# Four graph layers on one core: the last two row tiles of a layer in groups of one, a new order of work at a layer's end, and layer 0's one-hot blocks made by TensorE and ScalarE

### What is the reference?

```python
h = relu(layernorm(x)); x = x + layer0(h, adj)   # GAT, 4 heads, elu behind it
h = relu(layernorm(x)); x = x + layer1(h, adj)   # h@W + softmax(leaky(s1_i + s2_j)) @ h, 1 head
h = relu(layernorm(x)); x = x + layer2(h, adj)   # GAT, 4 heads
h = relu(layernorm(x)); x = x + layer3(h, adj)   # masked attention, softmax(q k / 8), 4 heads
```

### What was edited?

Groups 0 to 14 stay pairs of row tiles; tiles 30 and 31 become groups 15 and 16 of one tile each, in all layers, so that a layer has 17 groups. The order in which the engines do the work from group 13 on is new. In layer 0 the one-hot blocks are made as in layer 3: TensorE multiplies ST with the identity into PSUM bank 1, ScalarE copies to S. The ramp that VectorE compares with is then written at the start of layer 1. The rest of the diff (semaphore counts, slices by group size) follows from this.

```diff
+    def tiles(self, n):
+        return (2 * n, 2 * n + 1) if n < 15 else (n + 15,)
+    def group(self, t):
+        return t // 2 if t < 30 else t - 15
...
     def vec_weigh(self, e, L, t):
...
         for u in range(3):
             k0, k1 = 4 * u, min(4 * u + 4, KT)
-            if L.n < 3:
+            if L.n == 2:
                 self.vec_onehot(e, L, 3 * (T * L.n + t) + u)
...
-    def act_stage(self, e, t):
+    def act_stage(self, e, L, t):
+        for U in range(3 * (T * L.n + t), 3 * (T * L.n + t) + 3):
             many, _ = self.many(U)
...
+            e.activation(self.S[:, U % 4, 0:many, :].rearrange("p i n -> p (i n)"),
+                         self.bank(7 if L.n else 1, 0, P * many), ACT.Copy).then_inc(self.S_ok)
...
     def act_layer(self, e, L, lo, hi):
...
             if L.n == 0:
+                self.act_stage(e, L, 2 * n)
                 self.act_exp_elu(e, 2 * n)
-            if 0 < n < 15:
+            if n:
                 self.act_hidden(e, l, n - 1)
...
+            if L.n == 0:
+                self.act_stage(e, L, 2 * n + 1)
+            if n:
                 self.act_turned(e, l, n - 1)
...
+            self.act_exp(e, L, n + 1)
             if L.n == 0:
                 self.act_exp_elu(e, 2 * n + 1)
             self.act_root(e, l, n)
...
+        self.act_hidden(e, l, 13)
...
+        self.act_turned(e, l, 13)
+        self.act_rows(e, l, 13)
...
+        if L.n == 0:
+            self.act_stage(e, L, 28)
+            self.act_stage(e, L, 29)
+            self.act_exp_elu(e, 28)
+            self.act_exp_elu(e, 29)
+        self.act_root(e, l, 14)
+        self.act_exp_table(e)
+        self.act_hidden(e, l, 14)
+        self.act_turned(e, l, 14)
+        self.act_exp(e, L, 15)
+        self.act_rows(e, l, 14)
...
+        if L.n == 0:
+            self.act_stage(e, L, 30)
+            self.act_exp_elu(e, 30)
+        self.act_exp(e, L, 16)
...
+        self.act_root(e, l, 15)
+        if L.n == 0:
+            self.act_stage(e, L, 31)
+        self.act_hidden(e, l, 15)
+        self.act_turned(e, l, 15)
+        if L.n == 0:
+            self.act_exp_elu(e, 31)
+        self.act_root(e, l, 16)
+        self.act_rows(e, l, 15)
+        self.act_hidden(e, l, 16)
+        self.act_turned(e, l, 16)
+        self.act_rows(e, l, 16)
...
     def vec_layer(self, e, L, lo, hi):
...
+        self.vec_norm(e, l, 13)
...
+        self.vec_spread(e, L, 14)
+        self.vec_done(e, L, 28)
+        self.vec_done(e, L, 29)
+        self.vec_var(e, l, 14)
+        own(e, 12)
+        self.vec_norm(e, l, 14)
+        self.vec_scores(e, L, 15)
+        self.vec_shift(e, L, 15)
...
+        self.vec_spread(e, L, 15)
+        own(e, 13)
+        self.vec_scores(e, L, 16)
...
+        self.vec_shift(e, L, 16)
+        self.vec_done(e, L, 30)
+        self.vec_var(e, l, 15)
+        self.vec_spread(e, L, 16)
+        self.vec_norm(e, l, 15)
...
+        self.vec_done(e, L, 31)
+        self.vec_var(e, l, 16)
+        self.vec_norm(e, l, 16)
...
     def pe_layer(self, e, L, lo, hi):
...
+            self.pe_expand(e, L, n + 1)
+            self.pe_tile(e, L, 2 * n)
+            if n:
+                self.pe_hidden(e, l, n - 1)
+            self.pe_turn(e, L, n + 1)
+            self.pe_tile(e, L, 2 * n + 1)
+            self.pe_turn_back(e, L, n + 1)
+            if n:
+                self.pe_table(e, l, n - 1)
...
+        if L.n == 3:
+            self.pe_last_group(e, L, 14)
+            self.pe_turn(e, L, 16)
+            self.pe_tile(e, L, 30)
...
+        self.pe_expand(e, L, 15)
+        self.pe_hidden(e, l, 13)
+        self.pe_table(e, l, 13)
+        self.pe_tile(e, L, 28)
+        self.pe_tile(e, L, 29)
+        self.pe_turn(e, L, 15)
+        self.pe_hidden(e, l, 14)
+        self.pe_turn_back(e, L, 15)
+        self.pe_expand(e, L, 16)
+        self.pe_table(e, l, 14)
+        self.pe_tile(e, L, 30)
+        self.pe_turn(e, L, 16)
+        self.pe_turn_back(e, L, 16)
+        self.pe_tile(e, L, 31)
+        self.pe_hidden(e, l, 15)
+        self.pe_project(e, l, 15)
+        self.pe_hidden(e, l, 16)
...
+        self.pe_table(e, l, 16)
...
+    def pe_tile(self, e, L, t):
+        U = 3 * (T * L.n + t)
+        staged = L.n in (0, 3)
+        if staged:
+            self.pe_stage(e, L, U)
         for i in range(3):
+            if staged and i < 2:
+                self.pe_stage(e, L, U + i + 1)
             self.pe_add(e, L, U + i)
```

More of the change, by code:

```diff
@@ L574, in pair_p @@
     def pair_p(self, L, n):
-        return self.rows(L, 2 * n, 2)[:, :, :, self.pcols(L)].rearrange("p t k h -> p k t h")
+        t = self.tiles(n)
+        return self.rows(L, t[0], len(t))[:, :, :, self.pcols(L)].rearrange("p t k h -> p k t h")
     def tile_p(self, L, t):
@@ L834, in act_root @@
     def act_root(self, e, l, m):
-        st = self.stat
-        e.wait_ge(self.var_ok, 16 * l - 8 + m + 1)
-        e.activation(st[:, 18:20], st[:, 16:18], ACT.Sqrt).then_inc(self.rooted)
+        st, t = self.stat, self.tiles(m)
+        a, b = t[0] % 2, t[-1] % 2 + 1
+        e.wait_ge(self.var_ok, self.norms(l, m) + 1)
+        e.activation(st[:, 18 + a:18 + b], st[:, 16 + a:16 + b], ACT.Sqrt).then_inc(self.rooted)
     def act_hidden(self, e, l, m):
         st = self.stat
-        e.wait_ge(self.normed, 16 * l - 8 + m + 1)
+        e.wait_ge(self.normed, self.norms(l, m) + 1)
         if l == 1:
             if m >= 2:
-                e.wait_ge(self.tab_out[m % 2], self.stored(1, m - 2))
-                e.wait_ge(self.si_ok, 16 + m - 1)
-        else:
-            e.wait_ge(self.turned, 16 * l + m)
-        for j in range(2):
-            t = 2 * m + j
+                old = self.group(self.tiles(m)[0] - 4)
+                e.wait_ge(self.tab_out[old % 2], self.stored(1, old))
+                e.wait_ge(self.si_ok, self.units(1, m - 1))
+        else:
+            e.wait_ge(self.turned, self.units(l, m))
+        for t in self.tiles(m):
+            j = t % 2
             h = self.tbt[:, t % 4, 0:D] if l == 1 else self.hb[:, j, :]
@@ L867, in act_rows @@
         cols = D + 2 * H
+        tiles = (2 * m, 2 * m + 1) if l == 0 else self.tiles(m)
         if l == 3:
-            for j in range(2):
-                t = 2 * m + j
-                kv = self.tb[:, 512 * j:512 * j + 512]
+            for t in tiles:
+                kv = self.tb[:, 512 * (t % 2):512 * (t % 2) + 512]
                 e.wait_ge(self.projected, T * 3 + t + 1)
-                e.wait_ge(self.tab_out[j], 16 * (24 + t // 2))
+                if t >= 2:
+                    e.wait_ge(self.tab_out[t % 2], self.stored(3, t - 2))
+                else:
+                    e.wait_ge(self.tab_out[0], self.stored(2, 16))
+                    e.wait_ge(self.tab_out[1], self.stored(2, 15))
                 e.activation(kv, self.bank(7), ACT.Copy).then_inc(self.tabbed)
@@ L876, in act_rows @@
                 e.dma_start(self.tab_d[3][P * t:P * t + P, :], kv, allow_slow_non_contiguous=True
-                            ).then_inc(self.tab_out[j], 16)
+                            ).then_inc(self.tab_out[t % 2], 16)
             return
[L879 to L883, removed]
+        if m >= 2:
+            if l != 1:
+                old = m - 2 if l == 0 else self.group(tiles[0] - 4)
+                e.wait_ge(self.tab_out[old % 2], self.stored(l, old))
+            e.wait_ge(self.si_ok, self.units(l, m - 1))
+        for t in tiles:
             e.wait_ge(self.projected, T * l + t + 1)
             if l == 1:
-                e.activation(self.hw(m)[:, j, :], self.bank(7, 0, D), ACT.Copy)
+                e.activation(self.hw(m)[:, t % 2, :], self.bank(7, 0, D), ACT.Copy)
                 e.activation(self.tbt[:, t % 4, D:cols], self.bank(7, D, 2 * H), ACT.Copy).then_inc(self.tabbed)
@@ L941, in act_exp @@
             return
-        to = self.p_bank(L)
+        to = self.p_bank(L, n)
         if n:
-            e.wait_ge(self.weighed, 96 * max(L.n - 1, 0) + 6 * n)
+            e.wait_ge(self.weighed, 96 * max(L.n - 1, 0) + 3 * tiles[0])
         e.activation(to[:, 0:5], pt[:, 0:5, 0], ACT.Exp)
@@ L947, in act_exp @@
         if L.n == 3:
-            for t in range(2):
-                to = self.tile_p(L, 2 * n + t)
+            for t in range(c):
+                to = self.tile_p(L, tiles[t])
                 e.activation(to[:, 0:5], pt[:, 0:5, 0, t], ACT.Exp)
@@ L1051, in vec_var @@
     def vec_var(self, e, l, m):
-        st, vs = self.stat, self.vs
+        st, vs, t = self.stat, self.vs, self.tiles(m)
         mv = st[:, 12:16].rearrange("p (j s) -> p j s", j=2)
+        a, b = t[0] % 2, t[-1] % 2 + 1
         e.wait_ge(self.v, vs.n)
-        for j in range(2):
+        for j in range(a, b):
             e.bn_aggr(mv[:, j, :], st[:, 6 * j:6 * j + 6]).then_inc(self.v)
@@ L1333, in vec_dots @@
     def vec_dots(self, e, t):
-        L = LAYERS[3]
-        sc = self.sc[:].rearrange("p (k t h) -> p k t h", k=KT, t=2)
-        if t >= 2:
```

(136 more changed lines are left out.)

438 lines of the change are left out of this document (220 added, 218 removed).

### What does the profiler show before the change?

One profiled execution on the slowest core, in us unless ns is written; L12 is line 12 of the kernel. 1 busy time (PEld: TensorE's weight loads), 2 busy tenths in 40 slices (PEclk: granted clock), 3 DMA queues, 4 the chain that ended last, 5 costly groups with the idle time before them and its releaser, 6 DMA issues. The chain is left out here.

```text
span 2178.3 us, 24682 instructions
## 1 busy us (share of the span) xinstructions
PE 1396.4 (64%) x8310; PEld 1020.9 (47%) x8310; DVE 1550.3 (71%) x3408; ACT 577.3 (27%) x1038; POOL 1292.4 (59%) x1299
## 2 busy tenths in 40 slices
PE   3655233677677626666767447777887477777776
PEld 2434222455555414444555235555555265665555
DVE  3778897888888735555565256777776388888887
ACT  6777350222222201222222102322222011111111
POOL 0000077777776057777776277777772577777771
PEclk9985556877778858887788568988899789988998
DMA  9997034444444034444443244444542677777771
GB/s 374 405 368 254 14 99 115 112 120 117 116 116 107 15 92 107 113 114 112 114 112 100 58 106 128 138 138 135 139 137 86 189 224 228 219 215 212 214 214 57
DMA packets 151027, 328.57 MB, mean 151 GB/s; under 512 B 31210, under 2 KB 62832, under 8 KB 150896
## 3 DMA queue, kind: packets, MB, share of 16 engines
q0 software_dynamic: 71680, 213.24, 36.2%
q1 hardware_dynamic: 61552, 92.57, 11.8%
q10 hardware_dynamic: 17664, 21.12, 2.8%
HBM read 294.93 MB, written 31.90 MB: 150 GB/s over the span
## 5 line engine op out<-in xcount | busy, mean ns | idle before, releaser
L749 POOL DMA_INDIRECT s_gb<-s_tab,s_ji x1280 | 1288.2, 1006 | 591.9 <-issue 385.0
L1691 PE MATMUL ps<-s_gb,s_S 128*128 128x260 f32 (+1 forms) x2560 | 702.8, 435 | 30.1 <-DVE s_gb L1428 23.2
L1691 PEld LDWEIGHTS ps<-s_gb,s_S 128*128 128x128 f32 x2560 | 551.2, 222 | 131.3 <-DVE s_gb L1428 26.0
L1428 DVE TENSOR_TENSOR s_gb<-s_gb,ps 128x1024 f32<-128x1024 f32 (+1 forms) x288 | 290.7, 1032 | 1.2 <-ACT ps L946 1.2
L1607 PE MATMUL ps<-s_wx,s_hT 128*128 128x264 f32 (+2 forms) x512 | 222.8, 570 | 85.3 <-ACT s_tb L887 44.3
L1656 PE MATMUL ps<-s_ident,s_sc 128*16 128x128 f32 (+1 forms) x384 | 78.1, 362 | 226.5 <-DVE s_sc L1327 225.7
L1645 PE MATMUL ps<-s_qs,s_ST 128*128 128x256 bf16 x960 | 154.5, 324 | 44.7 <-DVE s_tmp L1348 29.9
L1607 PEld LDWEIGHTS ps<-s_wx,s_hT 128*128 128x128 f32 x512 | 111.0, 240 | 147.9 <-ACT s_tb L887 51.1
L1322 DVE TENSOR_TENSOR s_sc<-s_sc,s_gb 128x80 f32<-128x80 f32 (+1 forms) x48 | 11.1, 232 | 208.3 <-DMA s_gb<-s_tab,s_ji 205.9
L1656 PEld LDWEIGHTS ps<-s_ident,s_sc 128*16 128x16 f32 (+1 forms) x384 | 39.2, 110 | 251.4 <-DVE s_sc L1327 234.5
L1364 DVE TENSOR_TENSOR_SCAN s_F<-s_d,ps 16x768 f32<-16x768 bf16 (+1 forms) x64 | 111.4, 1740 | 60.3 <-PE ps L1656 59.6
(11 more groups left out here) (190 smaller groups left out, 1620.1 us busy)
## 6 DMA issues: line engine op xcount, KB each, us to landing
s_adj<-in_adj_dram SPq DMA_DIRECT2D x32, 2048.0 KB, 14.4
s_gb<-s_tab,s_ji POOLq DMA_INDIRECT x1280, 3.1
s_tab<-s_tb ACTq DMA_DIRECT2D x32, 260.0 KB, 3.7
s_tab<-s_tb ACTq DMA_DIRECT2D x32, 256.0 KB, 4.2
s_q<-s_qs SPq DMA_DIRECT2D x16, 384.0 KB, 2.8
s_qs<-s_q SPq DMA_DIRECT2D x32, 192.0 KB
s_tab<-s_tb ACTq DMA_DIRECT2D x16, 257.0 KB, 3.5
s_xs<-in_x_dram SPq DMA_DIRECT2D x8, 512.0 KB, 14.4
```

The source lines that it names most:

```text
L749: e.indirect_dma_start(gb[:, 0, k, :], None, self.tab_d[L.n], bass.IndirectOffsetOnAxis(ap=self.idx[:, t, k:k + 1], axis=0)).then_inc(self ...
L1428: e.tensor_tensor(vv[:, k0:k1], vv[:, k0:k1], wide(p[:, k0:k1, :], 3, L.hd), ALU.mult).then_inc(self.weighed)
L1691: m = e.matmul(o, self.S[:, z, i, :], g4[:, 0, k, lo:lo + o.shape[1]], start=(k == 0), stop=(k == KT - 1))
```

### How long did it take before?

| | |
|---|---|
| median of 3 runs | 2185.4 us (2185.33 to 2189.45) |
| profiled execution | 2180.02 us, span 2178.3 us |
| busy: TensorE / VectorE / ScalarE / GpSimd | 64% / 71% / 27% / 59% |
| 380 to 640 us (layer 0), VectorE / TensorE busy | 223.45 / 178.81 of 260 us, clock 0.79 |
| 840 to 1130 us (layer 1), VectorE / TensorE busy | 169.06 / 196.46 of 290 us, clock 0.82 |
| gathers (L749) | 1280, 1.006 us mean and 0.30 us of issue between them |
| a group's scan steps (L1364, L1366, L1368) at 1192.39 us | 1.74, 1.75, 0.95 us |
| layer 3's one-hot blocks: four matmuls (L1672), their copy (L915) at 2111.75 us | 0.40 us, 0.60 us |

### Faster or slower?

Run time went up by 2.2%.

The kernel after takes 2233.78 us (median of 8 runs, 2227.22 to 2236.93), the kernel before 2185.37 us beside it (8 runs, 2177.72 to 2189.64): a ratio of 1.0222, 95% interval 1.0204 to 1.0239. It is 48.4 us slower. The profiled execution took 2236.43 us, with a span of 2234.6 us; the span before was 2178.3 us.

A forecast was written before the change was run, and what follows sets the result against it. In layer 0 VectorE was taken as nearly full and TensorE's chain as long, not the gathers as the limit. 2185 + 7 (layer 0's pairs) + 19 (layer ends) = 2211 us, 8 in 10 between 2150 and 2235.

The forecast's parts named there:

- +7 us in layer 0's pairs: Layer 0's steady pairs: VectorE loses 3.5 us, staging puts back about 3; about 25.6 us a pair, +7 us over 14.
- +19 us at the ends of the layers: Layer ends: +9 us on layer 0's, +3 on layer 1's, +7 on layer 2's, 0 on layer 3's.
- The rival of pairs bound by VectorE alone: Layer 0's pairs: a chain bound by VectorE alone would give -17 us, then the gathers bind; no separate chance given.
- 5 us on tiles 28 and 29: Layer ends: moving pair 13's table work ahead of tile 28 delays tiles 28 and 29 by about 5 us.
- 8 to 10 us between tiles 30 and 31: Layer ends: the second group's own turn, scans, turn back and exponential put about 8 to 10 us between these tiles.
- 5 to 7 us saved at each end: Layer ends: single-tile groups shorten the last norm, projection and store by 5 to 7 us each.
- layer 3, where I put 0: Layer 3's end: the change was to cost 0 us there.
- The strongest rival: Layer 0's pairs give -17 us, early exponentials and table loads shorten three ends by 8 each; about 2145 us; faster 0.32.

### Why was the prediction right in its direction, and where it was off?

The prediction said slower, 2211 us, from +7 us in layer 0's pairs and +19 us at the ends of the layers (an end runs from tile 27's reciprocal, VectorE's first step on the finished sum of a tile, to the next layer's first gather). The kernel after takes 2233.78 us, 48.4 above the kernel before. The direction came out, by another sum: layer 0's pairs had the wrong sign (-12 and not +7) and the ends were put at a third of what they cost (19 of 61.2 us in the profiles). That the sum came as near as 23 us is luck: the first error took back part of the second.

**The main cause.** Two parts of the change at a layer's end cost some 50 us together, and making layer 0's one-hot blocks by TensorE and ScalarE (the staging) gave 12 back. One part is pair 13's table work (transposes, projection, table rows) ahead of tiles 28 and 29: put alone into the kernel before it took the time from 2183.72 to 2213.53 us (+29.8), and put back behind tile 29 in the kernel after it gave 2207.93 us (-25.9). The other is the split of the last pair into groups of one: with tiles 30 and 31 as one group again the kernel took 2211.70 us (-22.1). A kernel with the split and its second turn (the transposes ahead of the scans) one place earlier took 2218.98 us, 7.3 more than the one without the split, so the split did not pay with that either. Against these, the staging alone took the kernel before to 2172.03 us (-11.7). Of the 48.4 us, -11.7 + 25.9 to 29.8 + 22.1 are 36 to 40; some 8 to 12 us stay, in the rest of the new order (pair 14's table work, ahead of tile 30 before and after but now behind the turn back; the norms; ScalarE's order) and in how it meets the staging at layer 0's end. No run separates these. Nor is the table work's cost the same in each layer: alone in the kernel before it made the ends of layers 0 to 2 longer by 2.8, 9.3 and 17.4 us, of which the first is within the scatter of one profile.

**Layer 0's pairs: wrong sign.** I forecast 25.6 us a pair and +7 us over 14 pairs, since the staging would put back into TensorE's chain what VectorE lost. (From the 25.2 us of the pair that I had read, 14 pairs make 5.6 us; from the mean of 24.98, 8.7.) A pair went from 24.98 to 24.13 us (means over 13 pairs), 0.85 us shorter. VectorE had been busy 280.26 of 324.76 us and is busy 241.74 of 313.68 now, and in 260 us its waits for TensorE ahead of scans and reciprocals went from 23.1 to 48.0 us, so I take TensorE's chain, with ScalarE's copies in it, for the limit now; no run shows that by itself. I had called that chain as long as VectorE's work and then made it longer by the staging; it came out shorter than the old pair. Its waits for VectorE's weighing (6.2 us in 260 us before) are gone, those for ScalarE's copies (17.9 us in 260 us) are new, its waits for ScalarE ahead of the pair's transposes fell from 43.6 to 25.0 us and ahead of the projections from 31.2 to 24.6, and the granted clock in these pairs rose from 0.80 to 0.84; no run separates what each of these is worth. The rival of pairs bound by VectorE alone, -17 us until the gathers bind, was not reached but came nearer than +7. The gathers did not bind: GpSimd issued 200 of them in 260 us with 0.6 us of waiting, 26 us for a pair's 20, and stayed ahead of the 24.13 us pairs to the end of the layer, since it had begun some 90 us before the first aggregation.

**The table work ahead of tile 28: 5 us taken, 10 measured.** This is the step that failed most: I put 5 us on tiles 28 and 29 at each end for pair 13's table work ahead of them. From tile 27's reciprocal to tile 29's it took 22.3, 16.4 and 20.05 us in layers 0 to 2 before, and takes 27.95, 27.0 and 29.7 now: 5.6, 10.6 and 9.7 us more. The 5 us are about what these projections took where they stood, behind tile 29 (4.2 us, 1187.41 to 1191.6 us in layer 1). Where they stand now they wait for the norm, the transposes and ScalarE's copy, and tile 28 waits with them, as TensorE's order of work is fixed: in layer 1 VectorE began its one-hot blocks 2.6 us after tile 27's reciprocal (2.3 before), but its aggregation starts 15.0 us after it and not 5.0. The matmuls are also slower there, 2.13 and 1.24 us for a tile's projection against 1.16 and 0.71, since the clock fell (below): 3.0 us for the two tiles of the pair. Nor is the early table work of use: the next layer's first gather waits for the last tile's rows, and pair 13's rows are not the last.

**The split of the last pair: the gap was right, its net was not.** I put 8 to 10 us between tiles 30 and 31. Measured, from the end of tile 30's aggregation to the start of tile 31's: 9.3, 8.1 and 8.9 us in layers 0 to 2, where they ran back to back before. With TensorE's turn for tile 31 one line earlier, ahead of tile 30, the gap in layer 1 fell to 3.0 us and the kernel to 2218.98 us, so most of the gap is the scan (1.74 + 1.75 + 0.94 us) waiting for a turn that stood behind an aggregation. Against this I set 5 to 7 us saved at each end because one tile and not two goes through the last norm, projection and store. From the last reciprocal to the next layer's first gather it took 16.1, 17.4 and 16.9 us before and takes 12.8, 14.2 and 14.25 now: 3.3, 3.3 and 2.7 saved. And layer 3, where I put 0, lost 4.8 us; without the split its end was 53.8 us, against 53.1 before and 57.9 after.

**The early exponential: gained and lost again.** The strongest rival counted on the last groups' exponentials and table loads coming earlier, 8 us at each end. In layer 1 the first one-hot block of tile 30 comes 9.9 us after tile 29's reciprocal, not 16.6 as before. But TensorE's order has pair 14's projection (1218.29 to 1225.4 us) between the turn back and tile 30, where it stood ahead of the turn back before, so the aggregation starts 6.9 us after that block and not 1.5. From tile 29's reciprocal to tile 30's aggregation it is 16.8 us against 18.1: 1.3 us left of 6.7.

The three stretches of each end, before and after in us, by the timelines:

| stretch | layer 0 | layer 1 | layer 2 |
|---|---|---|---|
| tile 27's reciprocal to tile 29's | 22.3, 27.95 | 16.4, 27.0 | 20.05, 29.7 |
| tile 29's to tile 31's | 27.5, 43.6 | 28.8, 38.0 | 31.3, 45.75 |
| tile 31's to the next layer's first gather | 16.1, 12.8 | 17.4, 14.2 | 16.9, 14.25 |
| whole end | +18.3 | +16.6 | +21.5 |

### What carries over to other kernels?

Each engine here has a fixed order of work, so work moved ahead costs what it waits for in its new place, not what it took in its old one: read the chain of its inputs there, and ask what ready work stands behind it (here two tiles' aggregations, late by 5.6, 10.6 and 9.7 us at the three ends). Move work ahead only if something waits for its result; the next layer waited for the last tile's rows, and pair 13's rows had time. Splitting the last group of a pipeline gives it two latency chains in a row (turn, scan, turn back, exponential), so ask first whether the second chain can run under the first tile's work: here the split saved 3 us behind the last tile of a layer and lost 8 to 9 us between the two tiles. With the turn moved ahead that gap fell to 3 us in layer 1, and the kernel was still slower than without the split (2218.98 against 2211.70 us); no run shows a split that pays.

### What did the hardware show that I had not expected?

At layer 1's end a dense stretch is slowed by what stands ahead of it. In layer 1 of the kernel before, TensorE had aggregations and short work in turn after tile 27, and ran with a granted clock of 1.00 from 1171 to 1188 us, the upper of its two levels (2.4 GHz); two tiles took 4.59 and 4.51 us. In the kernel after, at the same place, it had from 1186.4 to 1189.5 us only four transposes of 0.66 us; then the granted clock was 0.50, the lower level (1.2 GHz), through pair 13's projections and into tile 28's aggregation, and 1.00 again from 1204 us. First the row of the kernel before, then those of the kernel after (columns: window and length, busy time and instructions of PE, PEld, DVE, ACT, POOL, granted clock, DMA share, GB/s):

```profile
1171.00:1188.00 17.00, 14.68 (x86) 11.41 (x86) 10.26 (x37) 4.20 (x9) 12.28 (x13) 1.00 0.46 121
```

```profile
1181.50:1186.50 5.00, 4.36 (x29) 2.67 (x28) 4.65 (x20) 2.51 (x6) 3.78 (x5) 1.00 0.43 97
1186.50:1189.50 3.00, 0.66 (x5) 0.42 (x5) 2.20 (x7) 1.70 (x4) 2.39 (x3) 0.92 0.80 201
1189.50:1196.60 7.10, 6.54 (x13) 3.35 (x13) 0.00 (x0) 0.39 (x1) 5.27 (x7) 0.50 0.37 107
1196.60:1200.00 3.40, 3.40 (x9) 2.75 (x9) 0.00 (x0) 0.39 (x1) 0.75 (x1) 0.50 0.54 152
1204.00:1209.00 5.00, 4.53 (x21) 3.60 (x19) 1.62 (x6) 0.00 (x0) 0.00 (x0) 1.00 0.00 0
```

Four projection matmuls took 1.16 us at 1181.93, before that stretch, and 2.13 us at 1189.49, behind it, 1.8 times as long, and the two tiles' aggregation took 11.94 us against 9.10. The kernel before with only pair 13's table work moved ahead shows the same (2.13 and 11.65 us, a clock of 0.50 from 1184.6 to 1191.7 us), and the kernel after with that work put back has a mean clock of 0.89 there and tiles of 6.25 and 4.51 us, so in these kernels the place of that work decides most of it. The Trainium skill, page "TensorE: Matmul & The Clock Gate", part 1, says that an idle array is clocked at 1.2 GHz and a busy one at 2.4; the trace agrees on the two levels, with granted clocks of 0.50 and 1.00. (TensorE was busy for 6.54 of the 7.10 us at 0.50: the busy share of a stretch does not tell its level.) The kernel before has such a fall too, later: behind the short work ahead of pair 14's projections its clock was 0.53 from 1195 to 1205 us, and tiles 30 and 31 took 10.71 us.
